# One key tile of eight weighed as a single single-precision product in both attention stages

**Trace summary.** The page is one execution under the profiler, slowest core; times in us unless marked ns, Lnnn a source line. Parts: engine busy times, 40 slices in busy tenths (PEclk is TensorE's granted clock), DMA queues, the critical chain, the costliest instruction groups (busy, mean ns, idle before and its releaser), DMA issues. The chain is left out here.

```text
span 2636.5 us, 50092 instructions
## 1 busy us (share of the span) xinstructions
PE 2247.7 (85%) x14564; PEld 1976.6 (75%) x14564; DVE 1909.4 (72%) x3516; ACT 1533.2 (58%) x2730; POOL 263.0 (10%) x355
## 2 busy tenths in 40 slices
PE   6996999989999524999999999995769888893787
PEld 5775877868778424999999999995657777772675
DVE  4457999989999544666666666663739888895887
ACT  3446988979899203555666665562227666772220
POOL 0002000000000121000000000002221111111200
PEclk9998999999999756999999999998669999997898
DMA  6993222122221325565555656663365545545100
GB/s 233 338 349 92 63 62 61 42 62 60 61 64 36 119 71 192 199 210 194 196 198 201 209 197 210 211 207 97 108 177 115 122 113 118 124 97 184 47 10 17
DMA packets 232615, 360.16 MB, mean 137 GB/s; under 512 B 80228, under 2 KB 139512, under 8 KB 232452
## 3 DMA queue, kind: packets, MB, share of 16 engines
q1 hardware_dynamic: 217908, 324.87, 39.2%
q0 software_dynamic: 6864, 20.86, 2.3%
q10 hardware_dynamic: 7680, 12.59, 2.0%
HBM read 268.28 MB, written 89.81 MB: 136 GB/s over the span
## 5 line engine op out<-in xcount | busy, mean ns | idle before, releaser
L927 DVE TENSOR_TENSOR a_pt_lo<-a_t,a_pt_hi 128x512 fp32r<-128x512 f32 x768 | 501.0, 685 | 75.6 <-ACT a_pt_hi L844 65.5
L844 ACT ACTIVATE a_pt_hi<-a_t 128x512 fp32r<-128x512 f32 x768 | 433.0, 598 | 181.4 <-PE a_t L766 148.2
L766 PE MATMUL a_t<-a_ident,a_p 128*128 128x128 f32 x3072 | 432.2, 278 | 28.5 <-DVE a_pt_lo L927 23.9
L837 ACT ACTIVATE a_p<-a_s,a_nmax 128x1024 f32<-128x1024 f32 x384 | 428.4, 1116 | 39.3 <-DVE a_nmax L919 29.2
L766 PEld LDWEIGHTS a_t<-a_ident,a_p 128*128 128x128 f32 x3072 | 356.8, 141 | 119.5 <-DVE a_pt_lo L927 45.9
L1406 PE MATMUL e_l<-e_h_hi,e_w_hi 128*128 128x256 f32 x1472 | 413.5, 281 | 0.0
L1408 PE MATMUL e_l<-e_h_hi,e_w_lo 128*128 128x256 f32 x1472 | 411.4, 279 | 0.0
L1407 PE MATMUL e_l<-e_h_lo,e_w_hi 128*128 128x256 f32 x1472 | 410.8, 279 | 0.0
L779 PE MATMUL a_o<-a_pt_hi,a_vz 128*128 128x512 f32 x768 | 338.5, 441 | 7.1 <-issue 6.1
L1548 DVE TENSOR_TENSOR e_w_lo<-e_raw,e_w_hi 128x1024 fp32r<-128x1024 f32 x276 | 321.4, 1219 | 16.8 <-ACT e_w_hi L1475 16.7
L919 DVE CUSTOM_DVE_ANT_0 a_s<-a_s,a_bias 128x1024 f32<-128x1024 f32 x256 | 312.9, 1223 | 9.4 <-DMA a_bias<-bias 6.0
(11 more groups left out here) (313 smaller groups left out, 3997.5 us busy)
## 6 DMA issues: line engine op xcount, KB each, us to landing
e_raw<-in_L_ffn_W_dram SPq DMA_DIRECT2D x276, 512.0 KB, 5.7
a_ks<-k1s SPq DMA_DIRECT2D x64, 256.0 KB, 3.7
a_ks<-k0s SPq DMA_DIRECT2D x192, 64.0 KB, 2.1
c_m_raw<-in_mask_Bx1xSxS_ik_dram SPq DMA_DIRECT2D x16, 512.0 KB, 6.7
k1s<-c_k_hi SPq DMA_DIRECT2D x8, 1024.0 KB, 5.8
k1s<-c_k_lo SPq DMA_DIRECT2D x8, 1024.0 KB, 8.5
v1s<-c_v_st SPq DMA_DIRECT2D x8, 1024.0 KB, 7.8
a_qs<-q1s SPq DMA_DIRECT2D x64, 128.0 KB, 2.5
```

The costliest lines, as they stand in the source:

```text
L766: ins = pe.transpose(t_ps[t % 2][:, u * P:(u + 1) * P], p[j % NP][:, u, t * P:(t + 1) * P], ident[:])
L837: act.activation(p[j % NP][:, t, :], s_ps[t % 2][:], ACT.Exp, bias=nmax[:, jb, t:t + 1], scale=-1.0, accum_out=sums[:, jb, t:t + 1]).then_ ...
L844: act.activation(pt_hi[t % NB4][:], t_ps[t % 2][:], ACT.Copy).then_inc(hi_moved.sem, 1)
L927: dve.tensor_tensor(pt_lo[t % NB4][:], t_ps[t % 2][:], pt_hi[t % NB4][:].bitcast(F32), ALU.subtract).then_inc(lo_moved.sem, 1)
```

**Timings so far.**

| what | value |
|---|---|
| time, median of 3 (lowest, highest) | 2615.65 us (2613.97, 2620.58) |
| the profiled execution: its own time, its span | 2638.01 us, 2636.5 us |
| busy share of TensorE, VectorE, ScalarE | 85%, 72%, 58% |
| a0, 260 to 790 us: TensorE, VectorE, ScalarE busy | 501.45, 499.99, 465.35 of 530 us |
| a1, 2000 to 2400 us: TensorE, VectorE, ScalarE busy | 349.63, 339.92, 273.59 of 400 us |
| granted clock in these two stretches | 0.99, 0.99 |
| L779 and L780, the two products of a tile | 768 each, mean 441 and 396 ns |

**Task.**

```python
# layer 0: 16 heads of 16, mask per query; layer 1: 8 heads of 64, one extra "null" key and value
scores = jnp.einsum('bhqd,bhkd->bhqk', query, key) * scale        # 4 batches, 512 queries, 1024 keys
scores = jnp.where(mask == 0, -jnp.inf, scores)
attn = jax.nn.softmax(scores, axis=-1)
out = jnp.einsum('bhqk,bhkd->bhqd', attn, value)
...
x = x + jnp.tanh(g_xattn[0]) * _L0_xattn_ref(_layernorm(x), ctx_1024, ctx_1024, mask, ...)
x = x + jnp.tanh(g_ffn[0]) * _L0_ffn_ref(_layernorm(x), ...)
x = x + jnp.tanh(g_xattn[1]) * _L1_xattn_ref(_layernorm(x), ctx_1024, mask_BxS2_bf1, ...)
x = x + jnp.tanh(g_ffn[1]) * _L1_ffn_ref(_layernorm(x), ...)
```

**Modification.** Of each head's eight key tiles the one with index 5 is copied by ScalarE whole, in single precision, into a buffer of its own (`pt_f`, two of them). VectorE makes no rest of it. TensorE multiplies it once, with both operands read as single precision, in place of the two products with `pt_hi` and `pt_lo`. The waits are counted anew: the transposes of tile 7 wait for ScalarE's copy of tile 5 alone, and VectorE's counter goes up seven times for a head.

```diff
--- before.py
+++ after.py
@@ -509,6 +509,8 @@
         p = [sp.sb(f"p{i}", [P, QT, CTX]) for i in range(NP)]
         pt_hi = [sp.sb(f"pt_hi{i}", [P, NT], F32R) for i in range(NB4)]
         pt_lo = [sp.sb(f"pt_lo{i}", [P, NT], F32R) for i in range(NB4)]
+        WHOLE = 5
+        pt_f = [sp.sb(f"pt_f{i}", [P, NT]) for i in range(2)]
         nmax, sums = sp.sb("nmax", [P, heads, QT]), sp.sb("sums", [P, heads, QT])
         dn, tot = sp.sb("dn", [P, CH, QT]), sp.sb("tot", [P, CH, QT])
         wcols, rcols = sp.sb("wcols", [P, QT, R]), sp.sb("rcols", [P, QT, P], F32R)
@@ -580,6 +582,10 @@
         MADE = 14 if null else 8
         block = sp.block()
 
+        def lows(h, t):
+
+            return h * (KT - 1) + t + 1 - (t > WHOLE)
+
         def end_at(j, t):
 
             if j > 0 and j % CH == CH - 1:
@@ -761,7 +767,12 @@
                 h = b * heads + j
                 if t == 0:
                     exped.wait(pe, h * QT + QT)
-                lo_moved.wait(pe, h * KT + t - 1)
+                if t == WHOLE + 2:
+                    hi_moved.wait(pe, h * KT + t - 1)
+                elif t >= 2:
+                    lo_moved.wait(pe, lows(h, t - 2))
+                else:
+                    lo_moved.wait(pe, h * (KT - 1) + t - 1)
                 for u in range(QT):
                     ins = pe.transpose(t_ps[t % 2][:, u * P:(u + 1) * P], p[j % NP][:, u, t * P:(t + 1) * P], ident[:])
                 ins.then_inc(turned.sem, 1)
@@ -775,7 +786,12 @@
                     v_split.wait(pe, (b * groups + g + 1) * group)
                     o_copied.wait(pe, b * groups + g)
                 first, last = t == 0 and e == 0, t == KT - 1 and e == group - 1
-                lo_moved.wait(pe, h * KT + t + 1)
+                if t == WHOLE:
+                    hi_moved.wait(pe, h * KT + t + 1)
+                    pe.matmul(o_ps[:], vz[i][:, t, e, :].bitcast(F32), pt_f[j % 2][:], start=first, stop=last
+                              ).then_inc(weighed.sem, 1)
+                    return
+                lo_moved.wait(pe, lows(h, t))
                 pe.matmul(o_ps[:], vz[i][:, t, e, :], pt_hi[t % NB4][:], start=first, stop=False)
                 pe.matmul(o_ps[:], vz[i][:, t, e, :], pt_lo[t % NB4][:], start=False, stop=last
                           ).then_inc(weighed.sem, 1)
@@ -841,7 +857,8 @@
                 n = (b * heads + j) * KT + t
                 turned.wait(act, n + 1)
                 weighed.wait(act, n - NB4 + 1)
-                act.activation(pt_hi[t % NB4][:], t_ps[t % 2][:], ACT.Copy).then_inc(hi_moved.sem, 1)
+                act.activation(pt_f[j % 2][:] if t == WHOLE else pt_hi[t % NB4][:], t_ps[t % 2][:], ACT.Copy
+                               ).then_inc(hi_moved.sem, 1)
 
             def copy_o(b, g):
                 k = b * groups + g
```

**Outcome.** The edit cost 0.82% of the run time.

The kernel after took 2640.38 us (median of 20 runs) against 2619.14 us for the kernel before in the same comparisons: ratio 1.0082, 95% interval 1.0055 to 1.011, slower by about 21 us. Its profiled execution had a span of 2656.2 us against 2636.5 us, 19.7 us more. Executions of either kernel fall into two groups some 20 us apart, mixed differently from one comparison to the next (before 2607 to 2625 and 2634 to 2642 us, after 2632 to 2642 and 2652 to 2661 us), so the kernel before has a median of 2619.14 us here and one of 2636.09 us in the experiments.

The account below looks back on a forecast made before the run. VectorE was taken to set the pace in a0 with TensorE right behind, and TensorE to become the limit after the change; 2616 us plus 11 for a0 plus 4 for a1 gave 2631 us, range 2609 to 2650.

Parts of the forecast that it names:

- The price of the product: TensorE, per head: single-precision product of 512 columns costs 0.86 to 0.92 us, 0.40 to 0.46 us more than two short products.
- TensorE's slack: In a0, TensorE trails VectorE by only some 0.08 us per pair of slots, about 0.3 us per head.
- How much the dropped move gives back in a0: In a0, VectorE loses 0.60 us per head, TensorE becomes the limit: +6 to +19 us over 64 heads, middle +11.
- full slip: Bound for a0 if the engines can slip fully against each other: a head grows by 0.1 us.
- no slip: Bound for a0 with long product in one pair, dropped move in another: a head grows by 0.25 to 0.3 us.
- +13 us for the product: In a1, TensorE's extra 0.4 us shows in most of the 32 heads, +13 us.
- 9 us given back: In a1, earlier release of the transposes and of VectorE's work at chunk ends returns perhaps 9 us, leaving +4.
- The way in which it might have been faster: Product cheaper or hidden in TensorE's waits, half of VectorE's 58 us off: 2587 us; faster by over 0.3%, chance 0.17.

**Why the prediction was right, and where its terms missed.**

**The main cause.** The change is slower, by 0.82% or about 21 us, because the single-precision product of 512 columns costs TensorE 0.86 us where the two short products cost 0.46 us, once in each of 96 heads, in a loop that can't absorb it. With that product alone, VectorE's work and all waits kept, the kernel took 2667.15 against 2636.09 us, ratio 1.0122. With VectorE's relief alone (the rest of tile 5 not made, two short products kept), it took 2628.56 us, ratio 0.9967. The two nearly add up: 1.22% - 0.33% = 0.89%, against 0.82% measured for both. The prediction had this mechanism; what it had wrong was sizes. (Below, a0 and a1 are the first and the second attention stage, with 64 and 32 heads over the four batches; a head is eight key tiles, weighed in four pairs of slots, one slot to a tile.)

**The price of the product.** The prediction put 0.86 to 0.92 us, from four products of 256 columns in the last stage that are eight records 0.23 us apart, and a gain of 0.40 to 0.46 us over the two short ones. In the kernel after, the product starts at 503.35 us, and the next short product behind it and two score products starts at 504.68: 1.33 us, less 2 x 0.23 us, is 0.86 to 0.87 us. (Records of TensorE overlap more than VectorE's: a short product's is 0.39 us long and the next starts after 0.23 us.) The term held at its low end. The Trainium skill says on the page "FP8 and Floating Point Precision", under "TensorE Precision Notes", that true FP32 takes four passes through the array. The trace comes near it: the two records start 0.43 us apart, and the product costs 3.7 times the 0.23 us of a short one.

**TensorE's slack.** The prediction read 0.08 us per pair of slots, some 0.3 us per head, from the lengths of eight merged transposes, 1.11 against 1.03 us. For a single pair that is right: right behind the product, where TensorE ran without being held up, a pair of the kernel after took 2.26 us, 0.08 less than 2.34. Over a head it was not to be had. With the product and unchanged VectorE work a head of a0 grew from 9.36 to 9.73 us, 0.37 of the 0.40 us: the pair with the product took 2.73 us, the next one 2.27, and the one behind it 2.39 again. The reading also implied that TensorE did not set the pace before, and that held: with one short product (0.23 us) taken from TensorE alone the ratio was 0.9992 (0.9982 to 1.0002).

**How much the dropped move gives back in a0: the term that was mis-sized.** The prediction had two bounds, "full slip" (+0.1 us per head, the relief of 0.60 us carried over into the pair with the product) and "no slip" (+0.25 to 0.3 us), and put +11 us for the stage, a little under the middle of 6 and 19 us. The head grew by 9.65 - 9.36 = 0.29 us, which is no slip, 0.29 x 64 = 18.6 us, and the stage by 16.7 us. The relief was worth little because VectorE's move of tile 6 could start only 0.11 us earlier. This distance stands in the trace of the kernel before:

```profile
505.36 1.11 ACT L844 ACTIVATE a_pt_hi<-a_t 128x512 fp32r<-128x512 f32 x2
```

The second of these copies, 0.60 us long, starts at 505.36 + 1.11 - 0.60 = 505.87 us. In the kernel after a move that waits for its copy starts 0.73 us behind the copy's start (501.37 and 502.10 us), which here would be 506.60 us, and the move started at 506.70 us. In the kernel after the same shows from VectorE's side: of the 0.60 us of the dropped move of tile 5, 0.35 us became a wait for ScalarE's copy of tile 6, which ScalarE starts 0.51 us behind that of tile 5 (500.86 and 501.37 us), and 0.14 us the reading of the maximum, which used to run together with the dropped move. Of the 0.11 us the next pair takes 0.07 back, where VectorE's first move starts 1.21 instead of 1.14 us after the maximum. So a head of a0 took 9.33 instead of 9.36 us with the relief alone. Waits of VectorE for ScalarE's copies rose from 132 (65.5 us) to 224 (98.0 us) over the kernel.

Lightening TensorE by 0.23 us as well (one short product for tile 5 in place of two) left the head at 9.33 us: one pair shrank to 2.18 us and the next grew to 2.47. So in a0 neither engine's sum of work is the limit once VectorE is relieved; as the traces read, the limit is the hand-over of each tile from TensorE's transposes to ScalarE's copy to VectorE's move. In the pairs that kept their moves VectorE still needs its 2.34 us.

**a1: the sum came near because two misses cancelled.** The prediction had +13 us for the product and 9 us given back, +4; measured were +1.6. With the product alone the stretch grew by 8.7 us, with the relief alone it fell by 4.9. Each term was some 4 us too large, so that their sum came near is luck. Of the 32 x 0.60 = 19 us of VectorE's work saved in this stage, some 10 us came back as another wait: before it writes the output tile `a_o_out`, VectorE waited for TensorE's `a_f` once (0.6 us) in the kernel before, and 16 times (10.5 us) in the kernel after and in the one with the relief alone. In pairs without work for the chunk's end the product shows in full: the starts of the transposes of the kernel after are

```profile
2165.86 1.03 PE L777 MATMUL a_t<-a_ident,a_p 128*128 128x128 f32 x8
...
2168.57 1.04 PE L777 MATMUL a_t<-a_ident,a_p 128*128 128x128 f32 x8
...
2171.69 1.03 PE L777 MATMUL a_t<-a_ident,a_p 128*128 128x128 f32 x8
```

2.71 and then 3.12 us, 0.41 more. Part of it comes back at the batches' ends, where VectorE holds up the transposes. The kernel before, then the kernel after, at the same such end:

```profile
2158.30 1.03 PE L766 MATMUL a_t<-a_ident,a_p 128*128 128x128 f32 x8
...
2162.86 0.66 PE L766 MATMUL a_t<-a_ident,a_p 128*128 128x128 f32 x4 [1.69 <-DVE a_pt_lo L927]
2163.85 0.97 PE L766 MATMUL a_t<-a_ident,a_p 128*128 128x128 f32 x4 [0.34 <-DVE a_pt_lo L927]
...
2168.22 1.03 PE L766 MATMUL a_t<-a_ident,a_p 128*128 128x128 f32 x8
```

```profile
2177.33 1.03 PE L777 MATMUL a_t<-a_ident,a_p 128*128 128x128 f32 x8
...
2180.04 0.60 PE L777 MATMUL a_t<-a_ident,a_p 128*128 128x128 f32 x4
2181.90 0.66 PE L777 MATMUL a_t<-a_ident,a_p 128*128 128x128 f32 x4 [1.25 <-DVE a_pt_lo L946]
...
2185.21 1.03 PE L777 MATMUL a_t<-a_ident,a_p 128*128 128x128 f32 x8
```

The first four transposes, which now wait only for ScalarE's copy of tile 5, wait for nobody, and the stretch takes 7.88 us instead of 9.92 although it has the long product in it. About half of that gain is not the relief: from 2162.86 to 2168.22 us the kernel before took 5.36 us, with the granted clock down to 0.52, and 4.34 us for the same part of its two other batch ends, with the clock at 1.00. At these two ends, where the clock was 1.00 in both kernels, the stretch takes 8.54 instead of 8.68 us and 8.07 instead of 8.64 us. So the relief, with its earlier release of the transposes, is worth more where VectorE alone holds the others up than in the steady loop, where it is worth next to nothing.

**The sum and the chances.** 2631 us was forecast, 15 us slower; 2640.38 us, 21 us slower, was measured, inside the range of 2609 to 2650. The term that was too low is a0's, 11 us forecast and 16.7 measured; a1's 4 us against 1.6 made up for some of it. The way in which it might have been faster, half of VectorE's 58 us coming off, is ruled out by the relief alone, which gave 9 us of 58.

**What to carry to other kernels.**

When two engines of a tile-by-tile loop are both near its period, work moved from the one to the other is charged in full to the one that gets it, and is credited to the one that loses it only as far as its next input is there: look for what the relieved engine will wait for next, here ScalarE's next copy, which let VectorE's next move start 0.11 us earlier and not 0.60. The start of that copy, and so this distance, stands in the trace of the kernel before. Price both sides by distances between starts in the same trace. The slack of an engine without visible gaps still shows in the length of a merged group, 1.11 against 1.03 us here, but it is slack of one pair and does not add up over the four: 0.03 us of the 0.3 were used. A single-precision product is cheap only against more than three short ones (0.86 against 0.23 us each), so replacing two of them has to be paid for by the other engine.

**What the runs showed of the hardware.**

ScalarE's rounded copy and its whole copy of a 128x512 tile cost the same in the kernel after, 597 ns in the median. TensorE's clock fell once at a batch end of a1. In the kernel before, after TensorE had stood idle 1.69 and 0.34 us before two groups of transposes, the granted clock was 0.52 from 2163.9 to 2167.1 us (the lower level, 1.2 GHz); in the kernel after, with one such wait of 1.25 us, it was 1.00 (2.4 GHz) at the same place. At the two other batch ends of a1 it was 1.00 in both kernels. There the kernel before had waits of 1.47 and 1.44 us, each followed by one of 0.34 us, and the kernel after had waits of 1.92 and 1.44 us. So the clock accounts for about 1.0 of the 2.04 us gained at that one end and for nothing at the two others. The columns are the stretch, its length, busy us and counts of each engine, and then the granted clock, the share of DMA time and GB/s:

```profile
2163.90:2167.10 3.20, 3.20 (x10) 2.61 (x11) 2.88 (x7) 2.41 (x6) 0.00 (x0) 0.52 0.85 143
```

```profile
2182.30:2184.70 2.40, 2.40 (x14) 1.48 (x12) 2.34 (x7) 2.12 (x4) 0.00 (x0) 1.00 1.11 210
```
